# An expert-weight product in eight passes over half the input columns instead of four over all of them

## What was changed

The stage now makes eight passes: each quarter of the output columns is done in two halves of the input columns. A weight block is 128 output by 512 input columns. Two buffers `wc0` and `wc1` of half the size hold the parts of alternate passes, so the blocks of the next pass are turned and split during the tiles of the present one, one block per tile (two in the first two tiles, none in the last two). The q weights are turned in the same way during the eighth pass. The first half's sums of all 16 tiles stay in SBUF (`c_part`), and GpSimd adds them to the second half's. The matmuls have 256 moving columns instead of 512 and accumulate high and low weight parts in the same PSUM columns; there are twice as many. Both sequences of a tile share a PSUM bank, and the two banks alternate by tile. The stores of `cT_d` move from ScalarE's queue to SyncE's.

```diff
-        wc = sb("wc", [P, E, KC, 2, QO], F32R, cond)
+        wc = [sb(f"wc{h}", [P, E, HC, 2, QO], F32R, cond) for h in range(2)]
+        c_part = sb("c_part", [P, NT, QO], F32, cond)
...
+        def wc_blocks(i):
+
+            n, t = divmod(i, NT)
+            if t >= NT - 2:
+                return ()
+            first = NT * (n + 1) + (2 * t if t < 2 else t + 2)
+            return (first, first + 1) if t < 2 else (first,)
...
-                        for k in range(KC):
-                            last = nc.tensor.matmul(
-                                acc[s][:, :], x_st[:, u, k, s, :, :].rearrange("p a n -> p (a n)"),
-                                wc[:, bass.ds(e, 1), k, :, :].rearrange("p e a n -> p (e a n)"),
-                                start=(k == 0), stop=(k == KC - 1))
...
+            def expert_products(i, s):
+
+                _, h, t, u = place(i)
+                e = pe.value_load(ids_sb[0:1, 2 * t + s:2 * t + s + 1], min_val=0, max_val=E - 1)
+                if s == 0 and i >= 2:
+                    pe.wait_ge(c_summed, 2 * i - 2)
+                for k in range(HC):
+                    for a in range(2):
+                        last = nc.tensor.matmul(acc[u][:, s * QO:(s + 1) * QO], x_st[:, i % 3, k, s, :, :].rearrange("p a n -> p (a n)"),
+                                                wc[h][:, bass.ds(e, 1), k, a, :].rearrange("p e n -> p (e n)"),
+                                                start=(k == 0 and a == 0), stop=(k == HC - 1 and a == 1))
+                if s:
+                    last.then_inc(cpair_done, 1)
+
+            def step(i):
+
+                if i + 2 < 2 * NT:
+                    turn_x(i + 2)
+                if i % NT == 0:
+                    pe.wait_ge(wc_lo_ready, i + NT)
+                pe.wait_ge(xs_hi_ready, i + 1)
+                pe.wait_ge(xs_lo_ready, i + 1)
+                late = wc_blocks(i)
+                for s in range(2):
+                    expert_products(i, s)
+                    if s < len(late):
+                        turn_block(late[s])
+
+            for g in range(NT):
+                turn_block(g)
+                if g in (NT // 2, NT // 2 + 2):
+                    turn_x((g - NT // 2) // 2)
+            over_steps(step, turn_c)
...
# ScalarE, per step
+                if i + 2 < STEPS:
+                    x_hi(i + 2)
+                late = wc_blocks(i)
+                for g in late[:1]:
+                    block_hi(g)
+                low_half(i)
+                for g in late[1:]:
+                    block_hi(g)
...
# VectorE, per step
+                if i + 2 < STEPS:
+                    x_lo(i + 2)
+                late = wc_blocks(i)
+                for g in late[:1]:
+                    block_lo(g)
+                for s in range(2):
+                    add_halves(i, s)
+                for g in late[1:]:
+                    block_lo(g)
```

More of the change, by code:

```diff
@@ L44, in adaln_attention_ffn @@
     OB = QO // P
+    HC = KC // 2
+    PASSES = 2 * QUARTERS
+    STEPS = PASSES * NT
     RANK = lora_a.shape[1]
@@ L188, in adaln_attention_ffn @@
             sem(n) for n in ("ids_in", "ident_ready", "cols_in", "cols_scaled", "consts_ready"))
[L189 to L197, removed]
+        x_loaded, xT_stored, xT_loaded = ([sem(f"{n}{r}") for r in range(3)] for n in ("x_loaded", "xT_stored", "xT_loaded"))
+        x_turned = sem("x_turned")
+        x_copied = sem2("x_copied")
+        wc_loaded = [sem(f"wc_loaded{r}") for r in range(RAW_SLOTS)]
+        wc_turned, wc_hi_ready, wc_lo_ready = (sem(n) for n in ("wc_turned", "wc_hi_ready", "wc_lo_ready"))
+        xs_hi_ready, xs_lo_ready, cpair_done, c_low_ready, c_summed = (
+            sem(n) for n in ("xs_hi_ready", "xs_lo_ready", "cpair_done", "c_low_ready", "c_summed"))
+        c_ready, c_turned, cT_ready, cT_stored = (sem2(n) for n in ("c_ready", "c_turned", "cT_ready", "cT_stored"))
+        w_loaded = sem("w_loaded")
         w_turned, w_hi_ready, w_lo_ready = (sem2(n) for n in ("w_turned", "w_hi_ready", "w_lo_ready"))
@@ L231, in start, with over_steps, place, c_tiles @@
                 eng.sem_inc(counter, 1)
[L233 to L265, removed]
+        def over_steps(main, tail):
+            for i in range(STEPS):
+                main(i)
+                if i >= 2 and place(i - 2)[1]:
+                    tail(i - 2)
+        def place(i):
+            n, t = divmod(i, NT)
+            return n // 2, n % 2, t, t % 2
+        def c_tiles(i):
+            q, _, t, _ = place(i)
+            return PAIRS * q + t // 2
+        def wc_blocks(i):
+            n, t = divmod(i, NT)
+            if t >= NT - 2:
+                return ()
+            first = NT * (n + 1) + (2 * t if t < 2 else t + 2)
+            return (first, first + 1) if t < 2 else (first,)
+        def wc_bank(g):
+            return (xps[0], xps[1], wps[1])[g % 3]
+        def wc_place(g):
+            n, b = divmod(g, NT)
+            if n == PASSES:
+                o, h = divmod(b, 2)
+                return tuple(w[:, HC * h:HC * (h + 1), o * P:(o + 1) * P] for w in (w0_hi, w0_lo))
+            e, ob = divmod(b, OB)
+            return tuple(wc[n % 2][:, e, :, a, ob * P:(ob + 1) * P] for a in range(2))
         def over_phases(eng, before, main, prep, tail, mid):
@@ L333, in blocks @@
         def blocks(p, b):
-            return KC * p + b
-        def w_banks(p, b):
-            return xps[2:4] if p == Q and b % 2 else wps
+            return KC * (p - 1) + b
         def nothing(*_):
@@ L388, in tiles @@
[L388 to L410, removed]
-                    load_w(K, 0)
-                over_tiles(sp, main, nothing)
@@ L414, in reload, with load_block @@
[L414 to L418, removed]
+            def load_block(g):
+                if g >= NT * (PASSES + 1):
+                    return
+                n, b = divmod(g, NT)
+                if g >= RAW_SLOTS:
+                    sp.wait_ge(wc_turned, g - RAW_SLOTS + 1)
+                rows = wq_rows[b // 2, b % 2, :, :] if n == PASSES else wc_rows[n // 2, n % 2, b // OB, b % OB, :, :]
+                sp.dma_start(wc_raw[:, g % RAW_SLOTS, :, :].rearrange("p k n -> p (k n)"), rows).then_inc(wc_loaded[g % RAW_SLOTS], 16)
@@ new lines, in load_xT, with store_c @@
+            def load_xT(i):
+                if i < 2 * NT + 3:
+                    for r in range(3):
+                        sp.wait_ge(xT_stored[r], 16 * ((i - 1 - r) // 3 if i - 3 < 2 * NT else 0))
+                sp.wait_ge(xs_lo_ready, i - 2)
+                _, h, t, _ = place(i)
+                sp.dma_start(x_tr[:, i % 3, :, :], xT_d[t, :, HC * h:HC * (h + 1), :]).then_inc(xT_loaded[i % 3], 16)
+            def store_c(i):
+                q, _, t, u = place(i)
+                sp.wait_ge(cT_ready[u], c_tiles(i) + 2)
+                sp.dma_start(cT_d[t, :, OB * q:OB * q + OB, :], cT_sb[:, u, :, :]).then_inc(cT_stored[u], 16)
@@ new lines, in step @@
+            def step(i):
+                if i + 3 < 2 * NT:
+                    load_x(i + 3)
+                if i + 2 < 2 * NT:
+                    store_xT(i + 2)
+                if 2 * NT <= i + 5 < STEPS:
+                    load_xT(i + 5)
+                for g in wc_blocks(i):
+                    load_block(g + RAW_SLOTS)
+                if i >= 3 and place(i - 3)[1]:
+                    store_c(i - 3)
+                if i == STEPS - NT:
+                    load_w(K, 0)
+                if i == STEPS - 8:
+                    for w in range(2):
+                        load_act(Q, w, 0, w)
@@ L439, in load_act @@
                 if p == Q and isinstance(t, int) and t < 2:
-                    for w in range(2):
-                        sp.wait_ge(xs_lo_ready[w], PAIRS * QUARTERS)
-                        sp.wait_ge(cpair_done[w], PAIRS * QUARTERS)
+                    sp.wait_ge(x_turned, 2 * NT)
                     sp.wait_ge(cT_stored[u], 16 * (PAIRS * (QUARTERS - 1) + 1) + 1)
@@ L581, in tail_last @@
                 sp.dma_start(out_rows[bass.ds(t, 1), :, :].rearrange("a p d -> p (a d)"), nat[:, u, :]).then_inc(out_stored[u], 16)
[L583 to L587, removed]
+            for g in range(RAW_SLOTS):
+                load_block(g)
+                if g % 2:
+                    load_x(g // 2)
+            for g in range(RAW_SLOTS, NT + RAW_SLOTS):
+                load_block(g)
+            for i in range(2):
+                store_xT(i)
+            over_steps(step, nothing)
+            for i in range(STEPS - 3, STEPS):
+                store_c(i)
             for u in range(2):
                 sp.wait_ge(cT_stored[u], 16 * QUARTERS * PAIRS + 1)
-                sp.wait_ge(w_turned[u], KC)
             over_phases(sp, nothing, main, prep, tail, nothing)
@@ L598, in _ @@
                 sp.wait_ge(tr_stored[u], 16 * PAIRS * 4 + 1)
-                sp.wait_ge(xT_stored[u], 16 * PAIRS)
+            for r in range(3):
```

(181 more changed lines are left out.)

156 lines of the change are left out of this document (28 added, 128 removed).

## What the kernel has to compute

```python
c = einsum('bsi,boi->bso', x, weight[expert_ids])            # 8 experts of 1024 x 1024
qkv = clip(einsum('bsd,ed->bse', c, w_qkv), -8, 8)           # q, k then get a layer norm
attn = softmax(causal(q @ k.T * scale + alibi)) @ v          # 32 heads of 32
x1 = x + attn @ w_out.T
c2 = x1 @ base_w.T + base_b + (x1 @ lora_a[ids].T) @ lora_b[ids].T
out = x1 + c2 @ W.T + b + gated_lora(c2)
```

## Where the time went without the edit

| | before |
|---|---|
| time, median of three runs | 1788.19 us (1787.12 to 1790.26) |
| time of the profiled execution | 1790.05 us |
| span of the profile | 1788.3 us |
| TensorE busy | 1719.2 us, 96% |
| VectorE, ScalarE busy | 787.0 us, 667.7 us |
| ScalarE copy of 64x512 from PSUM (`c_low`) | 0.595 us |
| VectorE sum of 64x512 (`c_sum`), of 128x512 (`wc` low part) | 0.680 us, 0.682 us |
| ScalarE copy of 128x512 (`wc` high part) | 0.598 us |
| granted TensorE clock, mean | 0.995 |

### Profiler output for the unedited kernel

How to read it: one execution, slowest core, us unless ns; L and a number is a source line. 1 busy time by engine, 2 the same in 40 slices (tenths; PEclk the granted TensorE clock), 3 DMA queues, 4 the chain that set the end, 5 groups by cost and what they waited for, 6 DMA issues and landing times.

```text
span 1788.3 us, 32821 instructions
## 1 busy us (share of the span) xinstructions
PE 1719.2 (96%) x11482; PEld 1421.9 (80%) x11483; DVE 787.0 (44%) x1449; ACT 667.7 (37%) x1212; POOL 357.1 (20%) x267
## 2 busy tenths in 40 slices
PE   6998989889999999999999999999999999999999
PEld 5876767667888888887666677788888999999988
DVE  5676666644333333334555556531112332333332
ACT  5675666654333343334444444422222222101010
POOL 0111111012121321232222223321212222111110
PEclk8999999999999999999999999999999999999999
DMA  8674646551232333334333333233435545232331
GB/s 300 241 285 171 228 181 221 199 185 61 104 106 94 106 115 104 110 95 142 106 106 110 112 113 111 96 136 134 164 130 148 121 125 117 79 117 91 104 110 58
DMA packets 154150, 243.04 MB, mean 136 GB/s; under 512 B 84060, under 2 KB 100444, under 8 KB 153572
## 3 DMA queue, kind: packets, MB, share of 16 engines
q1 hardware_dynamic: 144868, 233.75, 40.1%
q10 hardware_dynamic: 9216, 8.39, 1.4%
HBM read 178.90 MB, written 63.20 MB: 135 GB/s over the span
## 4 chain that ended last, share of the span: by engine, by line
PE 72%; issue 12%; DVE 6%; ACT 3%; DMA 3%; POOL 2%; SPq 1%; ACTq 0%; DVEq 0%; POOLq 0%
PE acc L777 43%; PE acc L652 11%; PE wps L777 6%; DVE wc L1127 2%; PE xps L884 2%; DMA la_raw<-in_L_cond_lora_A_w 2%; PE xps L709 2%; POOL nat L1418 2%; PE wps L684 1%; PE xps L627 1%; PE xps L867 1%; DVE c_sum L1155 1%; PE xps L752 1%; DMA wc_raw<-in_L_cond_weight 1%; PE xps L763 1%
## 5 line engine op out<-in xcount | busy, mean ns | idle before, releaser
L777 PE MATMUL acc<-w_hi,act_hi 128*128 128x512 f32 (+1 forms) x1280 | 501.1, 392 | 2.7 <-DVE w_lo L1170 1.8
L777 PE MATMUL acc<-w_lo,act_hi 128*128 128x512 f32 (+1 forms) x1280 | 494.9, 387 | 0.0
L777 PE MATMUL acc<-w_hi,act_lo 128*128 128x512 f32 (+1 forms) x1280 | 494.8, 387 | 0.0
L1388 POOL TENSOR_TENSOR act_lo<-act_raw,act_hi 128x1024 fp32r<-128x1024 f32 x92 | 224.3, 2438 | 970.6 <-ACT act_hi L983 970.6
L777 PEld LDWEIGHTS acc<-w_hi,act_hi 128*128 128x128 f32 x1280 | 240.8, 188 | 49.0 <-issue 3.4
L652 PE MATMUL acc<-wc,x_st 128*128 x1024 | 256.7, 403 | 21.2 <-DVE c_sum L1155 9.7
L777 PEld LDWEIGHTS acc<-w_hi,act_lo 128*128 128x128 f32 x1280 | 240.7, 188 | 43.5
L777 PEld LDWEIGHTS acc<-w_lo,act_hi 128*128 128x128 f32 x1280 | 241.2, 188 | 42.0
L652 PEld LDWEIGHTS acc<-wc,x_st 128*128 128x128 f32 x1024 | 190.0, 191 | 73.6 <-issue 35.9
L1221 DVE TENSOR_SCALAR nat<-acc 128x512 f32<-128x512 f32 x64 | 44.3, 692 | 247.4 <-PE acc L777 247.4
L983 ACT ACTIVATE act_hi<-act_raw 128x1024 fp32r<-128x1024 f32 x92 | 98.7, 1073 | 68.0 <-PE wps L845 67.1
(11 more groups left out here) (145 smaller groups left out, 2312.0 us busy)
## 6 DMA issues: line engine op xcount, KB each, us to landing
wc_raw<-in_L_cond_weight SPq DMA_DIRECT2D x64, 512.0 KB, 6.3
x_tr<-xT_d SPq DMA_DIRECT2D x48, 512.0 KB, 3.3
act_raw<-cT_d SPq DMA_DIRECT2D x48, 512.0 KB, 3.8
gl_st<-g_d SPq DMA_DIRECT2D x64, 136.5 KB, 2.7
x_in<-in_x SPq DMA_DIRECT2D x16, 512.0 KB, 3.7
xT_d<-x_tr SPq DMA_DIRECT2D x16, 512.0 KB, 3.8
cT_d<-cT_sb ACTq DMA_DIRECT2D x64, 128.0 KB, 2.7
w_raw<-in_L_attn_w_qkv SPq DMA_DIRECT2D x16, 512.0 KB
```

What stands on the lines that cost most here:

```text
L777: last = nc.tensor.matmul(dst, a[:, u, k, :], w[:, k, cols], start=(k == 0 and n == 0), stop=(close and k == KC - 1 and n == 2))
L1388: nc.gpsimd.tensor_tensor(act_lo[:, u, :, :], act_raw[:, u, :, :], act_hi[:, u, :, :].bitcast(F32), ALU.subtract).then_inc(act_lo_ready[u], 1)
```

## A guess before measuring

TensorE was taken to limit the whole kernel, with about 82 us of holes in the first stage. Phase Q would start at about 330 + 18 + 3 + 13 = 364 us, 48 earlier, the rest unchanged: 1742 us, range 1724 to 1768.

## Measured

Slower: a run takes 6.1% more time than it did.

The changed kernel takes 1899.03 us (median of 4 runs, 1895.95 to 1901.33) against 1789.22 us before (4 runs): a ratio of 1.0611, 95% interval 1.0587 to 1.0634. It is 6% slower.

A forecast was written before the change was run, and what follows sets the result against it.

The forecast's parts named there:

- 48 us in the first stage: First stage: filling holes on TensorE lets phase Q start at about 364 us instead of 412.4, 48 earlier.
- a step then holds about 2.4 us of TensorE work: First stage, each step: about 2.4 us on TensorE against about 2.0 on ScalarE and 2.05 on VectorE.
- 0.1 us for stalls: First stage: an allowance of 0.1 us of stall per step, 13 us in all.
- The price of a 256-column matmul: First stage: 0.117 us each by proportion, so doubling the count is nearly free, 2048 x 0.117 = 240 us.
- the rival named in the prediction, a weight load that no longer hides: First stage: 256-column matmuls cost 0.15 us, 68 us more, ending near 1808 us; only slower overall got a chance, 0.09.
- Transfers need 250 to 320 GB/s; 410 was reached: First stage: the transfer rate needed, 250 to 320 GB/s, lies below the 410 reached earlier.
- the earlier start: Start of first stage: half the bytes before the first product, about 4.8 MB at 300 to 400 GB/s, some 26 us.
- the filling of the block stages: Between quarters and before Q: stalls on the copies, part of about 82 us of TensorE holes, get filled.

## Afterwards

### Why the prediction was wrong

The forecast was 1742 us (1724 to 1768), faster by 48 us in the first stage; the kernel took 1899 us. The direction was wrong.

**The main cause: TensorE's own instruction stream.** The prediction's step "a step then holds about 2.4 us of TensorE work", with 0.1 us for stalls, left out what the sequencer of TensorE has to run between the matmuls: for each group of eight a register load of the expert's number (0.47 us in the records), and for each matmul an addition that makes its address (0.046 us). Measured, a step takes 3.60 us. With a fixed expert and no register work, nothing else changed, it takes 2.35 us in an undisturbed pass, and the kernel 1790.9 instead of 1899.0 us: 108 us. Neither half does it alone: with the loads kept and unused the kernel took 1793.1 us (2.35 us a step), with the additions kept and the loads replaced by a move 1809.5 us (2.62 us a step). Together they are longer than the engine's work: 2.62 + 2 x 0.47 = 3.56 us, an estimate that puts the loads' records on top of the measured step and comes out at the 3.60 measured. It is their length and hardly the wait for a loaded value: with every load moved a step ahead of its use the first stage ended 5.4 us earlier and the kernel still took 1894.9 us.

The Trainium skill, in "Perfetto Trace Analysis" under Sequencer Loop, says that a sequencer pushes engine instructions into a queue and starts executing control instructions in its own microcode. The traces agree: the 0.30 us loads and 0.046 us register operations are records of TensorE's sequencer (PEldq), not of the array. That they delay the matmuls behind them is what the runs add.

The same stream had been there before the change and was nearly hidden. A tile then had sixteen matmuls and two loads, as a step has now; but its matmuls had 512 columns and kept the array busy for 16 x 0.235 = 3.76 us. TensorE's waits ahead of these matmuls that nothing in the profile explains, before (40 to 412 us) and after (40 to 520 us):

```profile
PE acc L652 <- issue: 2.4, 10, 0.3
PE acc L656 <- issue: 56.9, 137, 0.8
```

The change gave nearly the same list of instructions half the columns, so 3.60 us of stream met about 2.35 us of work, 128 times instead of 64. Going back to 512 columns with half the matmuls, loads and address use kept, took 1804.0 us (2.60 us a step).

**The price of a 256-column matmul was nearly right.** Forecast from 364 and 512 columns: 0.117 us. Without register work sixteen in a row stand 0.125 us apart. That the step of 2.35 us agrees with the 2.4 forecast is in part luck: the matmuls are dearer than forecast, and the transposes cheaper (four take 0.35 us, where 0.109 us each would give 0.44). The spacing of 0.141 us in the changed kernel is not a price of 256 columns: it comes with the additions (0.14 us in the run with additions and no loads). Nor is it the rival named in the prediction, a weight load that no longer hides: every weight load is still there when the step falls to 2.35 us.

**The second error: transfers.** Without register work the forecast should have held, and it did not: phase Q began at 412.2 us, not 364. The step "Transfers need 250 to 320 GB/s; 410 was reached" compared rates only. In the run without register work the first products start at 27.27 us, about as forecast. The first quarter, the 32 steps in which x is loaded, turned and stored, lasts until 151.93 us: 124.7 us, where the prediction's own terms (32 steps of 2.5 us and 14 us of transposes of x) give 94. The remaining 96 steps take 260.3 us, against 240. So about 31 of the 48 us lie in the first quarter and 20 in the rest (the start was 3 us better than the sum had it). The DMA engines are full in neither, as the windows of that run show (the first quarter, then the rest):

```profile
27.27:151.93 124.66, 99.63 (x785) 95.16 (x785) 77.76 (x140) 67.21 (x122) 11.51 (x15) 0.96 0.71 220
151.93:412.24 260.31, 242.18 (x2018) 237.46 (x2017) 205.24 (x386) 180.26 (x338) 40.97 (x49) 0.99 0.69 216
```

The first quarter of that run: TensorE's wait, the waits of the queue which issues the transfers (SPq, SyncE's), the loads of x (count, size, us to landing), and the chain of waits:

```profile
PE xps L626 <- DMA x_in<-in_x: 24.4, 17, 2.6
```
```profile
SPq L391 <- DVE x_tr L1146: 55.5, 15, 4.9
SPq L391 <- ACT x_tr L946: 12.6, 11, 2.2
```
```profile
x_in<-in_x SPq DMA_DIRECT2D x29, 256.0 KB, 4.1
```
```profile
by line: DMA x_in<-in_x 50.0%; PE acc L655 11.9%; PE xps L626 9.8%; DVE x_st L1142 4.4%; SPq L378 4.0%; ACT x_st L942 3.8%; DVE x_tr L1146 3.4%; DMA cT_d<-cT_sb 2.8%; issue 2.5%; PE xps L635 2.4%; SPq L391 1.8%; SPq L406 1.8%; PE wps L635 1
```

TensorE is idle for 25 us there, and 24.4 of them are waits for the loads of x, which take half of the chain. Each load is issued from one queue behind a store that waits for the copy of the turned x (68 us in all), and then takes some 4 us to land, nearly two steps. The granted clock of TensorE fell to its lower level, 1.2 GHz, for a while behind some of these waits (0.50 from 41.42 to 43.27 us, after 2.16 us of waiting); by its mean of 0.96 that is some 5 us more, an estimate from (1 - 0.96) x 124.7.

The later quarters lose to another wait, for the stores of the sums (the same tables, 151.93 to 412.24 us):

```profile
PE wps L645 <- ACT cT_sb L921: 14.8, 18, 2.6
ACT cT_sb L921 <- DMA cT_d<-cT_sb: 42.7, 36, 3.4
SPq L400 <- DVE x_st L1142: 143.4, 92, 3.2
```

TensorE waits 14.8 us for ScalarE's copy of the turned sums, and ScalarE waits for the store of an earlier tile to free the buffer. The change itself had moved these stores to SyncE's queue, where each now stands behind a load of x that waits until VectorE has split an earlier part (143 us in all). Both readings are argued from the trace; no run changed the order of that queue or moved the stores back. In the changed kernel little of it shows (4.2 us of waits for x), since steps of 3.60 us leave the transfers time.

**What held:** the earlier start (first product at 29.2 us against 38.4 before, forecast 26), and the filling of the block stages, as such: without register work the array runs without a hole in the later passes over the first half of the columns.

### What to carry to other kernels

Count the instruction stream of an engine as a resource of its own: register loads, address additions and dispatch per group, against the array's time for that group. Splitting matmuls in two leaves the columns the same and doubles the stream; where addresses come from a register, that can turn a hidden cost into the limit (here 3.60 us of stream for 2.35 us of work). Holes that the trace puts down to "issue" on an engine that nobody keeps waiting are the sign to read the queue's own records. A load moved earlier helps a full stream little (5 of 110 us here). And a transfer rate that was once reached does not say that a transfer comes in time: look at what stands ahead of it in its queue.

### What the runs showed of the hardware

- A register load of TensorE with its two followers took 0.47 us in the stream, an address operation 0.046 us, and an address that is ready in a register nothing that the time shows: with 16 address operations in the whole stage the kernel took 1790.3 us, with none 1790.9.
- The 256 loads are hidden where no address is computed for each matmul (1793.1 us, 2.35 us a step), and appear in about full length where one is (two of 0.47 us a step; 3.60 us with them, 2.62 with moves in their place).
- Matmuls of 256 columns with a weight load each ran 0.125 us apart without register work, those of 512 columns 0.235 in the kernel before.
